# A code-book layer whose first weights are loaded in the norm ahead, half of them split there

### What does this kernel compute?

```python
h = h + _L2_attn_ref(_layernorm(h), ...)
h = h + _L2_ffn_ref(_layernorm(h), ...)

def _ssinf3(x, P, C, W1, b1, W2, b2, G1, g1b, G2, g2b):     # S, R, M, K, H, G = 8, 16, 64, 4, 32, 64
    z = jnp.einsum('nd,sdr->nsr', xf, P)
    scores = jnp.einsum('nsr,smr->nsm', z, C)
    topv, topi = jax.lax.top_k(scores, K)
    w = jax.nn.softmax(topv, axis=-1)
    ...
    h = jax.nn.gelu(jnp.einsum('nsr,nskrh->nskh', z, W1g) + b1g)
    yl = jnp.einsum('nskh,nskhr->nskr', h, W2g) + b2g
    comb = jnp.einsum('nskr,nsk->nsr', yl, w).reshape(xf.shape[0], S * R)
    out = jax.nn.gelu(comb @ G1 + g1b) @ G2 + g2b
    return out.reshape(shp)
```

### What does the change do?

The buffers `proj`, `codes`, `sel_w`, `wide_gates` and `hp` move to a stage `codw` that encloses norm and layer. Their loads are issued at the start of the norm, `w1` in two halves with a semaphore each. VectorE splits half 0 of `w1` behind its last work in the norm, and half 1 where it split the whole before, at the start of the layer. TensorE waits for the first half ahead of the first 16 spreading turns, and for the second ahead of the other 16; it waits for the remaining nine loads only behind the first 16.

```diff
@@ norm_stage, the end of VectorE's program
+            if tail is not None:
+                tail(v)
@@
-def codes_stage(nc, m, a):
+def split_w1(nc, v, w, h):
+    x, part = w.w1[:, h], [p[:, h] for p in w.w1_part]
+    base = 3 * h
+    v.wait_ge(w.w1_in[h], 16)
+    nc.vector.tensor_copy(part[0], x).then_inc(w.split_own, 1)
+    v.wait_ge(w.split_own, base + 1)
+    nc.vector.tensor_tensor(x, x, part[0], ALU.subtract).then_inc(w.split_own, 1)
+    v.wait_ge(w.split_own, base + 2)
+    nc.vector.tensor_copy(part[1], x).then_inc(w.split_own, 1)
+    v.wait_ge(w.split_own, base + 3)
+    nc.vector.tensor_tensor(part[2], x, part[1], ALU.subtract).then_inc(w.w1_split, 1)
+
+
+def codes_stage(nc, m, a, w):
...
-            for dst, src in ((proj[:], "S_proj"), (codes[:], "S_codes")):
-                sp.dma_start(dst, a[src]).then_inc(p_in, 16)
-            sp.dma_start(w1, a["S_w1"]).then_inc(w1_in, 16)
-            for dst, src in ((sel_w[:].bitcast(I16), "sel_w"), (sel_z[:].bitcast(I16), "sel_z"),
+            for dst, src in ((sel_z[:].bitcast(I16), "sel_z"),
...
-            pe.wait_ge(p_in, 32)
+            pe.wait_ge(p_in, 48)
             for h in range(2):
                 project(0, h, first_turn(h), first_ready)
             pe.wait_ge(first_kept, 2)
             for t in range(GS):
                 score(0, t, first_turn(2 + t), first_ready)
-            pe.wait_ge(w_in, 16 * N_IN)
             pe.wait_ge(w1_split, 1)
             for i in range(N_W // 2):
                 spread_w1(i, first_turn(first_w(i)))
+            pe.wait_ge(w_in, 16 * N_IN)
             for sub in range(SS):
                 spread_z(0, sub, first_turn(FIRST_ZR + sub), first_ready)
+            pe.wait_ge(w1_split, 2)
             for i in range(N_W // 2, N_W):
                 spread_w1(i, first_turn(first_w(i)))
...
-            v.wait_ge(w1_in, 16)
-            own.step(nc.vector.tensor_copy(w1_part[0], w1))
-            own.step(nc.vector.tensor_tensor(w1, w1, w1_part[0], ALU.subtract))
-            own.step(nc.vector.tensor_copy(w1_part[1], w1))
-            nc.vector.tensor_tensor(w1_part[2], w1, w1_part[1], ALU.subtract).then_inc(w1_split, 1)
+            split_w1(nc, v, w, 1)
             rest_z(0)
@@
 def s_l2ffn(nc, m, a):
-    norm_stage(nc, m, a, "n5")
-    codes_stage(nc, m, a)
+    with Stage(nc, "codw") as s:
+        w = Loads()
+        w.proj, w.codes = s.sb("proj", [DC, 2, 2 * P]), s.sb("codes", [P, 2, 4 * SM])
...
+        norm_stage(nc, m, a, "n5", ahead=[
+            (w.w1[:, 0], a["S_w1"][:, 0], w.w1_in[0]), (w.proj[:], "S_proj", w.p_in), (w.codes[:], "S_codes", w.p_in),
+            (w.sel_w[:].bitcast(I16), "sel_w", w.p_in), (w.w1[:, 1], a["S_w1"][:, 1], w.w1_in[1])],
+            tail=lambda v: split_w1(nc, v, w, 0))
+        codes_stage(nc, m, a, w)
```

More of the change, by code:

```diff
@@ L239, in norm_stage @@
 def norm_stage(nc, m, a, name, src=None, router=None, n_routes=0, affine=None, add_src=False, ahead=(), gate=None,
-               wide=None):
+               wide=None, tail=None):
     src = m.h if src is None else src
@@ L1557, in first_w @@
     return W1_AT + i + (SS if i >= N_W // 2 else 0)
-def codes_stage(nc, m, a):
+def split_w1(nc, v, w, h):
[10 more added lines that the diff above has]
+def codes_stage(nc, m, a, w):
     with Stage(nc, "cod") as s:
-        proj = s.sb("proj", [DC, 2, 2 * P])
-        codes = s.sb("codes", [P, 2, 4 * SM])
+        proj, codes, sel_w, wide_gates, hp = w.proj, w.codes, w.sel_w, w.wide_gates, w.hp
+        p_in, w1_split = w.p_in, w.w1_split
         sel_z = s.sb("sel_z", [P, 4, NPART, KR], BF16)
-        sel_w = s.sb("sel_w", [P, 4, NPART, KR], BF16)
         sel_g = s.sb("sel_g", [P, NBLK, P], BF16)
@@ L1577, in codes_stage @@
         turned_gates = s.sb("turned_gates", [P, 2, GT])
-        wide_gates = s.sb("wide_gates", [P, GRING, QD, GT])
-        hp = [s.sb(f"hp{i}", [P, QS, GT]) for i in range(HOLD)]
         ex = s.sb("ex", [P, GS * SS, SM])
@@ L1591, in codes_stage @@
         b2 = comb_t[:].rearrange("p h t -> p (h t)")[:, 0:2 * NSP * 32].rearrange("p (n r) -> p n r", r=32)
-        w1 = wide_gates[:].rearrange("p i j t -> p (i j t)")[:, 0:2 * SM * SH].rearrange("p (h f) -> p h f", h=2)
-        w1_part = [hp[i][:].rearrange("p j t -> p (j t)").bitcast(BF16).rearrange("p (h f) -> p h f", h=2)
-                   for i in range(NPART)]
+        w1_part = w.w1_part
         up = [s.psum(f"up{i}", [P, 512]) for i in range(BANKS)]
@@ L1599, in codes_stage @@
         first_bank = up + gate + [misc]
-        names = ("w_in p_in w1_in w1_split first_ready first_kept zeroed misc_ready misc_kept z_high z_low z_rest_ready z_mid "
+        names = ("w_in first_ready first_kept zeroed misc_ready misc_kept z_high z_low z_rest_ready z_mid "
                  "shifted exped weighted w_high w_rest w_mid w_low up_ready gate_ready h_ready gated downed "
                  "comb_kept b2_ready dve act_own").split()
-        (w_in, p_in, w1_in, w1_split, first_ready, first_kept, zeroed, misc_ready, misc_kept, z_high, z_low, z_rest_ready, z_mid,
+        (w_in, first_ready, first_kept, zeroed, misc_ready, misc_kept, z_high, z_low, z_rest_ready, z_mid,
          shifted, exped, weighted, w_high, w_rest, w_mid, w_low, up_ready, gate_ready, h_ready, gated, downed,
@@ L1607, in codes_stage @@
         gates_in = [s.sem(f"gates_in{i}") for i in range(GRING)]
-        N_IN = 10
+        N_IN = 9
         block = s.block()
@@ L1647, in bring_gates @@
                                    [SH, ET, QD * GT])).then_inc(gates_in[step % GRING], 16)
-            sp.wait_ge(w1_split, 1)
+            sp.wait_ge(w1_split, 2)
             send_gates(0)
@@ L2097, in s_l2ffn @@
 def s_l2ffn(nc, m, a):
-    norm_stage(nc, m, a, "n5")
-    codes_stage(nc, m, a)
+    with Stage(nc, "codw") as s:
+        w = Loads()
+        w.proj, w.codes = s.sb("proj", [DC, 2, 2 * P]), s.sb("codes", [P, 2, 4 * SM])
+        w.sel_w = s.sb("sel_w", [P, 4, NPART, KR], BF16)
+        w.wide_gates = s.sb("wide_gates", [P, GRING, QD, GT])
+        w.hp = [s.sb(f"hp{i}", [P, QS, GT]) for i in range(HOLD)]
+        w.w1 = w.wide_gates[:].rearrange("p i j t -> p (i j t)")[:, 0:2 * SM * SH].rearrange("p (h f) -> p h f", h=2)
+        w.w1_part = [x[:].rearrange("p j t -> p (j t)").bitcast(BF16).rearrange("p (h f) -> p h f", h=2) for x in w.hp]
+        w.p_in, w.split_own, w.w1_split = s.sem("p_in"), s.sem("split_own"), s.sem("w1_split")
+        w.w1_in = [s.sem(f"w1_in{h}") for h in range(2)]
+        norm_stage(nc, m, a, "n5", ahead=[
[3 more added lines that the diff above has]
+        codes_stage(nc, m, a, w)
 DI, DS, DT, TAPS = 2 * D, 16, 12, 4
```

### What does the profiler show before the change?

How to read it: one execution, slowest core, us unless ns; L and a number is a source line. 1 busy time by engine, 2 the same in 40 slices (tenths; PEclk the granted TensorE clock), 3 DMA queues, 4 the chain that set the end, 5 groups by cost and what they waited for, 6 DMA issues and landing times. The chain is left out here.

```text
span 3321.6 us, 39040 instructions
## 1 busy us (share of the span) xinstructions
PE 2369.9 (71%) x12620; PEld 1433.3 (43%) x12620; DVE 2277.9 (69%) x5846; ACT 1593.0 (48%) x2954; POOL 1046.7 (32%) x578
## 2 busy tenths in 40 slices
PE   5859994889888876699931112689889787774456
PEld 4646662334333334499721111322222366663345
DVE  5753334898989996111288997588888699997521
ACT  3221114666665742021117773677878546655111
POOL 2000002888988982467300000000000033443032
PEclk9969996899999997799955555899999899997578
DMA  2230002122222220611100000334436400000221
GB/s 55 35 119 1 1 0 97 77 102 102 89 90 102 102 89 1 185 36 40 61 4 1 0 1 2 109 122 151 146 121 191 137 1 1 1 1 1 121 86 57
DMA packets 86534, 219.12 MB, mean 66 GB/s; under 512 B 35709, under 2 KB 53339, under 8 KB 76891
## 3 DMA queue, kind: packets, MB, share of 16 engines
q1 hardware_dynamic: 80188, 204.38, 18.2%
q0 software_dynamic: 6144, 12.25, 1.2%
HBM read 199.46 MB, written 25.03 MB: 68 GB/s over the span
## 5 line engine op out<-in xcount | busy, mean ns | idle before, releaser
L2251 POOL TENSOR_TENSOR mam_st<-mam_du,mam_b_rows 128x1536 f32<-128x1536 f32 x128 | 442.4, 3457 | 81.5 <-PE mam_ysum L2321 57.5
L2483 DVE TENSOR_TENSOR_SCAN mam_st<-mam_da,mam_st 128x512 f32<-128x512 f32 x384 | 441.1, 1204 | 38.7 <-ACT mam_da L2423 35.1
L2321 PE MATMUL mam_ysum<-mam_st,held_ident 128*128 128x512 f32 x768 | 365.5, 613 | 0.0
L1879 ACT ACTIVATE cod_hp<-cod_up,cod_b 128x512 f32<-128x512 f32 x512 | 317.0, 704 | 84.0 <-PE cod_up L1740 83.9
L2423 ACT ACTIVATE mam_da<-mam_delta,mamw_decay 128x508 f32<-128x508 f32 x384 | 251.6, 681 | 180.2 <-DVE mam_st L2483 144.8
L2622 POOL TENSOR_TENSOR att_probs<-att_se,att_neg 128x1536 f32<-128x1536 f32 x16 | 55.0, 3439 | 812.3 <-DVE att_neg L2832 812.3
L2321 PEld LDWEIGHTS mam_ysum<-mam_st,held_ident 128*128 128x128 f32 x768 | 150.6, 198 | 153.7 <-issue 150.2
L692 DVE SCALAR_TENSOR_TENSOR held_h<-x_dn,held_gate,held_h 128x192 f32<-128x192 f32 x256 | 89.1, 411 | 182.9 <-PE x_dn L659 181.2
L2832 DVE MATCH_REPLACE8 att_neg<-att_top,att_neg 128x128 f32<-128x128 f32 x768 | 201.1, 276 | 0.4 <-issue 0.3
L2021 DVE TENSOR_TENSOR cod_hp<-cod_hp,cod_gate 128x512 f32<-128x512 f32 x256 | 164.2, 685 | 47.1 <-ACT cod_hp L1879 46.7
L1740 PE MATMUL cod_up<-cod_zr,cod_w1r 96*128 96x512 bf16 x512 | 180.8, 392 | 10.8 <-ACT cod_hp L1879 9.4
(11 more groups left out here) (552 smaller groups left out, 5391.4 us busy)
## 6 DMA issues: line engine op xcount, KB each, us to landing
cod_wide_gates<-gate_scratch SPq DMA_DIRECT2D x128, 512.0 KB, 3.9
mam_b_rows<-b_scratch SPq DMA_DIRECT2D x32, 1024.0 KB, 6.8
mam_c_rows<-b_scratch SPq DMA_DIRECT2D x32, 1024.0 KB, 4.7
slot_scratch<-in_slot_fresh SPq DMA_DIRECT2D x2, 3860.0 KB, 14.9
sw_w<-in_L_w SPq DMA_DIRECT2D x1, 6144.0 KB, 18.7
gr_w<-in_L_w SPq DMA_DIRECT2D x1, 5376.0 KB, 43.3
gr_w<-in_L_w SPq DMA_DIRECT2D x1, 4608.0 KB
sw_w<-in_L_w SPq DMA_DIRECT2D x1, 4608.0 KB, 31.4
```

Source lines behind the costliest of these rows:

```text
L1879: nc.scalar.activation(hp[step % HOLD][:, j, :], up[u % BANKS][:], ACT.Gelu_apprx_tanh, bias=b1[:, sub * HT + f:sub * HT + f + 1]).then_in ...
L2251: nc.gpsimd.tensor_tensor(st[it % N_ST][:], du[r % 2][:], along(b_rows[:, p % RING, n % PIECE, :], 1, [P, MC, MT]), ALU.mult)\
L2321: last = nc.tensor.matmul(ysum[:, c, :], m.ident[:], st[it % N_ST][:, c, :], start=False, stop=(it % DS == DS - 1))
L2483: nc.vector.tensor_tensor_scan(fs, fa, fs, 0.0, ALU.mult, ALU.add).then_inc(scanned, 1)
```

### How long did it take before?

| what | value |
|---|---|
| time, median of three | 3315.72 us (3312.53 to 3320.55) |
| the profiled execution, time and span | 3323.41 us, span 3321.6 us, mean granted clock 0.856 |
| norm stage, first to last instruction | 2062.22 to 2080.21 us |
| preparation of the code-book stage | 2080.93 to 2147.7 us, where the first gelu begins |
| granted TensorE clock 2091.5 to 2105 us, 2105 to 2125 us, 2125 to 2135 us | 0.81, 0.87, 1.00 |
| the loop, 2148 to 2608 us | PE busy 408.4 of 460 us, DVE 392.8, ACT 373.2, granted clock 0.96 |
| last DVE instruction of the stage to the first of the next, after `cod` (one stage closes), after the projection ahead of `n5` (two close) | 0.95 us, 1.39 us |

### What did the forecast say?

The prediction took a serial chain, not a busy engine, to bound the kernel where the change acts: 11.9 us earlier spreading plus 2.0 us clock minus 0.4 us closing gives 13.5 us, so 3302 us, range 3296 to 3310 us.

### Faster or slower?

The kernel needs nearly the same time, 0.28% less.

The changed kernel takes 3308.61 us (median of 11 runs, 3306.56 to 3313.56); the kernel before, run beside it, takes 3320.45 us (3312.53 to 3323.7). The ratio is 0.9972 with a 95% interval of 0.9964 to 0.9981, which on 3318 us is 9.3 us faster, between 6.3 and 11.9 us. The means of the two sets of eleven runs lie 9.1 us apart, the medians 11.8 us. The profiled execution of the changed kernel took 3308.44 us, with a span of 3306.7 us.

A forecast was written before the change was run, and what follows sets the result against it.

The forecast's parts named there:

- The start of the layer: Code-book layer: half the split (6.8 us) in the norm starts the layer 1.8 us later, but the projection 2.2 us earlier.
- The start of the spreading: TensorE in the layer: spreading starts when the scores end, at 2093.3 instead of 2105.14, 11.9 us earlier.
- The clock behind the wait: First spreading matmuls: without idle time before them, twelve take about half of 4.62 us at the higher clock, adding 2 us.
- Half 1: VectorE in the layer: the second half of `w1` is split by 2089.7, long before it is needed.
- The closing: End of the layer: closing one more stage costs 0.4 us (1.39 against 0.95 us).
- The step that failed: Whole kernel: the sum 11.9 + 2.0 - 0.4 = 13.5 us faster, with everything behind the spreading moving along.
- The strongest way to the other side: Loop: granted clock falling from 0.96 to 0.92 gives back about 17 us, for 3319 us.

### Why was the prediction right in its mechanism and too high in its sum?

**The main cause.** The kernel became 9.3 us faster (ratio 0.9972, 0.9964 to 0.9981) because two waits left a serial chain at the start of the code-book layer: VectorE no longer waits 16.2 us for the weights, and TensorE no longer waits 9.7 us for their split. From the first instruction of the norm to the first gelu of the loop the chain took 85.5 us before and 72.0 us after, 13.4 us less. When these 13.4 us were put back as a plain delay, with all else left changed, the kernel was no longer faster (ratio 1.0013, 1.0003 to 1.0022): a chain 13.5 us longer than the changed kernel's made it 13.6 us slower than the changed kernel.

**Which part of the change does it.** With the loads moved but TensorE still waiting for the whole split, the chain took 79.0 us, 6.5 us less than before, and the kernel's time did not measurably move (0.9997, 0.9987 to 1.0007). Letting TensorE start on half 0, with both halves still split in the layer, brought the chain to 72.8 us and the kernel to 0.9980. Moving half 0 into the norm brought only 0.7 us more in the traces (72.0 us; 0.9972, whose interval overlaps that of 0.9980). Its split outlasts ScalarE's work there by 2.1 us and so delays the layer, but it leaves VectorE free for z, for which TensorE otherwise waits 2.97 us. Leaving projection, codes and selection matrices in the layer cost 4.6 us of the chain (76.6 us, 0.9986).

**The start of the layer: right.** I said that the layer would start 1.8 us later in the chain and the projection 2.2 us earlier. The projection began 20.9 us after the norm did, and I had said 20.7 us; before it was 22.8 us. The layer itself started 2.1 us later in the chain, since half of the split took 7.1 us and not 6.8.

**The start of the spreading: right, a little high.** I forecast 11.9 us earlier, and it was 10.9 us (32.0 against 42.9 us after the norm began). The missing microsecond is in the projection: its eight matmuls took 6.85 us where they had taken 6.00. In the seven traces in which TensorE had been idle for 3.96 us or more ahead of them they took 6.00 to 7.06 us, so a microsecond is what the moment at which the granted clock rises is worth here. By the Trainium skill, "TensorE: Matmul & The Clock Gate", Part 1, this moment is run-variable, since the monitor's window runs freely and doesn't start anew with the kernel; these rows agree (behind the same idle time of 1.83 us the eight took 3.67 us in one trace and 5.37 us in another).

**The clock behind the wait: right.** I added 2 us because the spreading would no longer start at the lower clock, and from the first spreading matmul to the first gelu it became 2.5 us shorter (42.55 to 40.05 us). With the wait of 9.49 us back in place twelve of the matmuls took 4.74 us, without it 2.75 us.

**Half 1: later than said, at no cost.** I had its split end 27.5 us after the norm began, and it ended at 31.4 us (2088.23), mostly because its first cast took 4.55 us and not 1.22. TensorE needs half 1 only behind its first 16 turns and z, so nothing waited for it.

**The closing: right.** VectorE was idle for 1.35 us between the layer and the next norm, and 0.95 us before: 0.4 us, as forecast.

**The step that failed.** The sum of 13.5 us took all the rest of the kernel as unchanged: it has no term for it but the closing. The chain gave about what was forecast for it (13.4 us, of 11.9 + 2.0), but the whole kernel gave 9.3 us, and the interval of 6.3 to 11.9 us leaves 13.5 out. The trace has 3.3 us of the difference in unchanged code behind the layer (708.8 against 705.6 us), where matmuls of the attention ran at a lower granted clock: one group of 24 took 2.83 us and not 1.53, and some 2 us were lost at the start of the attention, whose first 20 us had a granted clock of 0.83 and not 0.91. I had named the clock only as a way in which the loop could become slower, and there it did nothing: it was 0.96 before and 0.97 after.

**What stays open** is what causes the loss of some 4 us outside the chain (13.4 less 9.3, between 1.5 and 7.1 us). In the traces it goes with the shorter chain: the part behind the layer took 705.3 to 705.7 us in all four traces whose chain takes 85 us, and 708.8 to 709.3 us in four whose chain is shorter (in the fifth of these, with a delay behind the layer, 716.0 us, of which 8.8 are the delay). In the runs it doesn't: with the chain's length restored by a delay in the norm the profiled execution has 705.4 us there, and yet that kernel took 4.3 us more than the one before in its eleven runs, of which the profiled one was the fastest. All six kernels tried that load `w1` in the norm (the changed one, its parts and its two delays) gained 4.1 to 6.1 us less than their chain became shorter, each number uncertain by about 3 us, whatever the length of the chain. The kernel that has the enlarged frame of buffers and nothing else took 1.7 us more than the one before, and its interval (1.3 us faster to 4.6 us slower) leaves open whether the frame or what comes with the early loads costs the 4 us; no run separates the two further. With the attention moved 8.8 us later, behind a shortened chain, the loss was halved in the trace (688.3 us from the attention's first matmul to the end, against 686.5 and 690) and not seen to shrink in the runs. So the loss is measured, and where the changed kernel's one trace has it is shown, but its cause isn't.

**The strongest way to the other side**, the loop's clock falling from 0.96 to 0.92, didn't come about; the loop and the closing together took 468.3 us before and 469.0 us after.

**The time.** I forecast 3302 us, from a median of 3315.72 us of three runs; eleven runs gave 3308.61 us, within the range of 3296 to 3310 us but near its end. Some 4 us of the miss is the loss outside the chain, and the rest is the start, since the kernel before itself had a median of 3320.45 us beside the changed one and of 3317.7 to 3318.1 us in the later comparisons. How much falls to each is uncertain by some 3 us, as the medians lie 11.8 us apart and the ratio says 9.3.

### What carries over to other kernels?

Where an engine waits for a load and another for what the first makes of it, move the load ahead, but also cut the work so that the consumer can start on the first piece: the loads alone took 6.5 us off the chain, the halves another 6.3 us, and the place of the first half 0.7 us. Before putting work of one engine into an earlier stage, see by how much that engine is done ahead of the others there: here it was 5 us, and 7.1 us of split went in, so 2.1 us came out on top. When a chain gets shorter, widen the forecast by what the rest of the kernel can lose or win: here 9.3 of 13.4 us arrived, with an interval of 6.3 to 11.9 us. And don't place a loss of 4 us by one trace each: the unchanged code ahead of the norm alone differed by up to 7.3 us between traces.

### What did the runs show of the hardware?

A cast of 128x2048 on VectorE took 1.22 us in the norm and 4.55 us at the start of the layer, where GpSimd's fill of 128x4096 (3.51 us) began 0.04 us ahead of it; the same cast took 1.22 us again for the next half, and the subtraction of two tensors took 2.29 us in both places. All kernels that cast at the start of the layer show 4.55 us, the one with the casts put in as a delay too. The cast ended 1.08 us behind the fill, about its own time, as if it had waited the fill out; no run took the fill away, so this is read from the rows side by side. The Trainium skill, "GPSIMD Engine Reference", section 1, has the SBUF interfaces shared with VectorE, with contention for instructions in a 2-port mode or with two SBUF inputs. The rows agree for the cast, if it runs in such a mode, which they don't show. The subtraction has two SBUF inputs, and the one that began 0.43 us ahead of the end of GpSimd's second, small fill (1x512, 1.48 us) took its usual 2.29 us, so over this short overlap the rows show no contention for it. The 3.3 us more of the cast were not on the chain of the changed kernel, since TensorE needs half 1 much later; in the kernel with both halves split in the layer they stood ahead of TensorE's wait of 0.74 us for half 0 and of 2.97 us for z.

The same eight projection matmuls took 3.67 and 5.37 us in the two kernels in which TensorE had been idle for 1.83 us ahead of them, and 6.00 to 7.06 us in the seven traces in which it had been idle for 3.96 to 17.7 us. So the split that holds the closing of the norm back by 2.1 us costs a little more than these 2.1 us: the projection behind it also starts at the lower clock for longer. This part was seen only side by side; no run varied the idle time alone.
